# Spreading maxima over the partitions: TensorE for the first graph and the weights, one DMA for each later pair

## The edit

For graph 0, each partition's maximum is reduced to one column (`peak`); TensorE transposes that column and the two columns of weight sums, each broadcast to 128 columns, into `probs_ps`, and VectorE reduces from there. This comes after all but one of the products made ahead of the first step, and `scale` for graph 0 stands before the split of the last of them. Graph 1 keeps its copy and DMA. For each later pair, one copy lays both graphs' maxima, one DMA transposes both squares, and one reduction and one `scale` work on two columns. (New semaphores and the sizes of tiles are left out.)

```diff
@@ -231,7 +233,7 @@
 
         def scaled_at(i):
-            return {0: 2, NG: 4}.get(i, 2 * (i + 2))
+            return {0: 2, NG: 4, 1: 6}.get(i, 2 * (i // 2 + 3))
 
 
@@ -244,7 +246,8 @@
             return []
 
         def laid_in(p, last, g):
-            return [2 * of + side for of, side, j in peaks_in(p, last, g) if j == TILES // 2 - 1]
+            rounds = [(1, 1, 1)] if p == 0 and g == 1 else []
+            return rounds + ([(p + 2, 2 * (p + 1), 2)] if g == 3 * TILES - 1 and not last else [])
 
         EARLY = TILES
@@ -314,13 +317,11 @@
                 into = node_set(p, side)
                 sp.dma_start(nodes[into][:, 2 * j:2 * j + 2, :], x_v[2 * p + side, j]).then_inc(x_in[into][j], 16)
 
-            def spread_peaks(graph, rows):
-
-                sp.wait_ge(peaks_laid, graph + 1)
-                if graph > 0:
-
-                    sp.wait_ge(tops_made, graph)
-                sp.dma_start_transpose(spread16[:, 0:rows, :], peaks16[:, 0:rows * P]).then_inc(spread, 16)
+            def spread_peaks(nth, count):
+                sp.wait_ge(peaks_laid, nth)
+                sp.wait_ge(tops_made, nth)
+                sp.dma_start_transpose(spread16[:, 0:count, :], peaks16[:, 0:count * P]).then_inc(spread, 16)
 
             def transpose(p, v):
 
@@ -347,8 +348,8 @@
                                  nodes[made][:, 2 * j:2 * j + 2, :]).then_inc(stored[made][j], 16)
                 if exists(p, last, g - 1):
                     transpose(p, g - 1)
-                for graph in laid_in(p, last, g - 1):
-                    spread_peaks(graph, 1)
+                for nth, _, count in laid_in(p, last, g - 1):
+                    spread_peaks(nth, count)
                 if s == 1 and not last and t >= TILES // 2:
                     for side in range(2):
                         if p > 0:
@@ -385,8 +386,6 @@
             for t in range(ADJ_RING, FIRST_ADJ):
                 load_adj(0, t, t)
 
-            sp.wait_ge(sums_laid, L)
-            spread_peaks(0, 1 + L)
             for g in FIRST:
                 for n in range(2 * g - 2, 2 * g):
                     if 0 <= n < FIRST_ADJ:
@@ -489,6 +488,9 @@
 
                     r = g % RING
                     act.wait_ge(masked, p * STEPS + (g + 1))
+                    if p == 0 and g == 0:
+                        act.wait_ge(tops_made, 1)
                     if g > 0:
 
                         act.wait_ge(lows16_made, p * STEPS + g)
@@ -540,34 +542,35 @@
                 dve.wait_ge(x_in[held][j], 16 * (p // 2 + 1))
                 if p > 0:
 
-                    dve.wait_ge(tops_made, 2 * (p - 1) + side + 1)
+                    dve.wait_ge(peaks_laid, p)
                 nc.vector.tensor_reduce(out=peaks[:, side, j:j + 1],
                                         in_=nodes[held][:, 2 * j:2 * j + 2, :].rearrange("p a d -> p (a d)"),
                                         axis=AX.X, op=ALU.max, apply_absolute_value=True).then_inc(peaks_made, 1)
 
-            def lay_peaks(graph):
-
-                side = graph % 2
-                dve.wait_ge(peaks_made, 4 * graph + 4 if graph < 2 else 8 * (graph // 2) + 7 + side)
-                if graph > 0:
-
-                    dve.wait_ge(spread, 16 * graph)
-                nc.vector.tensor_copy(peaks16[:, 0:P].rearrange("p (j r) -> p j r", j=TILES // 2),
-                                      peaks[:, side, :, None].to_broadcast([P, TILES // 2, 2 * P // TILES])
+            def lay_peaks(nth, graph, count):
+                dve.wait_ge(peaks_made, 8 * (graph // 2) + 8)
+                if nth > 1:
+                    dve.wait_ge(spread, 16 * (nth - 1))
+                first = 0 if count == 2 else 1
+                nc.vector.tensor_copy(peaks16[:, 0:count * P].rearrange("p (s j r) -> p s j r", s=count, j=TILES // 2),
+                                      peaks[:, first:2, :, None].to_broadcast([P, count, TILES // 2, 2 * P // TILES])
                                       ).then_inc(peaks_laid, 1)
 
-            def scale(i, reach, layer, nth):
-
-
-                nc.vector.tensor_scalar(bound[:, i:i + 1], reach, top[:, 1 + layer:2 + layer], SMALLEST,
+            def scale(i, count, reach, layer, nth):
+
+                cols = slice(i, i + count)
+                nc.vector.tensor_scalar(bound[:, cols], reach, top[:, 1 + layer:2 + layer], SMALLEST,
                                         ALU.mult, ALU.max).then_inc(scale_step, 1)
                 dve.wait_ge(scale_step, 2 * nth + 1)
-                nc.vector.tensor_single_scalar(exponent[:, i:i + 1], bound[:, i:i + 1].bitcast(int32), EXPONENT,
+                nc.vector.tensor_single_scalar(exponent[:, cols], bound[:, cols].bitcast(int32), EXPONENT,
                                                ALU.bitwise_and).then_inc(scale_step, 1)
                 dve.wait_ge(scale_step, 2 * nth + 2)
-                nc.vector.tensor_scalar(z_up[:, i:i + 1].bitcast(int32), exponent[:, i:i + 1], -1.0, 268 * ONE_BIT,
+                nc.vector.tensor_scalar(z_up[:, cols].bitcast(int32), exponent[:, cols], -1.0, 268 * ONE_BIT,
                                         ALU.mult, ALU.add).then_inc(scaled, 1)
-                nc.vector.tensor_scalar(z_down[:, i:i + 1].bitcast(int32), exponent[:, i:i + 1], 1.0, -29 * ONE_BIT,
+                nc.vector.tensor_scalar(z_down[:, cols].bitcast(int32), exponent[:, cols], 1.0, -29 * ONE_BIT,
                                         ALU.mult, ALU.add).then_inc(scaled, 1)
 
             def layer_scale():
@@ -580,15 +583,16 @@
                 nc.vector.tensor_scalar(later_top[:, 2:3], later_top[:, 0:1], NORM_REACH, later_top[:, 1:2],
                                         ALU.mult, ALU.add).then_inc(later_tops, 1)
                 dve.wait_ge(later_tops, 3)
-                scale(NG, later_top[:, 2:3], 1, 1)
-
-            def graph_scale(graph):
-
-                dve.wait_ge(spread, 16 * (graph + 1))
-                nc.vector.tensor_reduce(out=bound[:, graph:graph + 1], in_=spread16[:, 0, :], axis=AX.X,
+                scale(NG, 1, later_top[:, 2:3], 1, 1)
+            def graph_scale(nth, graph, count):
+                cols = slice(graph, graph + count)
+                dve.wait_ge(spread, 16 * nth)
+                nc.vector.tensor_reduce(out=bound[:, cols], in_=spread16[:, 0:count, :], axis=AX.X,
                                         op=ALU.max).then_inc(tops_made, 1)
-                dve.wait_ge(tops_made, graph + 1)
-                scale(graph, bound[:, graph:graph + 1], 0, graph + 1)
+                dve.wait_ge(tops_made, nth + 1)
+                scale(graph, count, bound[:, cols], 0, nth + 1)
 
             def step(p, last, g):
                 s, t = g // TILES, g % TILES
@@ -644,13 +648,6 @@
                     r = u % RING
                     dve.wait_ge(y_made, p * STEPS + (u + 1))
                     nc.vector.bn_stats(stats[:, r, :], y[:, r, :]).then_inc(stats_made, 1)
-
-                if p == 0 and g == 0:
-                    dve.wait_ge(spread, 16)
-                    nc.vector.tensor_reduce(out=top[:, :], in_=spread16[:, :, :], axis=AX.X,
-                                            op=ALU.max).then_inc(tops_made, 1)
-                    dve.wait_ge(tops_made, 1)
-                    scale(0, top[:, 0:1], 0, 0)
 
                 if s == 0:
                     make_penalty(nc.vector, dve.wait_ge, p, 2 * t + 1, penalties)
@@ -662,12 +659,12 @@
                     nc.vector.bn_aggr(moments[:, r, :], stats[:, r, :]).then_inc(moments_made, 1)
                 for of, side, j in peaks_in(p, last, g):
                     chunk_peak(of, side, j)
-                for graph in laid_in(p, last, g):
-                    lay_peaks(graph)
+                for laid in laid_in(p, last, g):
+                    lay_peaks(*laid)
                 if p == 0 and g == 2:
                     layer_scale()
-                for graph in laid_in(p, last, g - 3):
-                    graph_scale(graph)
+                for laid in laid_in(p, last, g - 3):
+                    graph_scale(*laid)
                 projections(p, groups_of(last, g))
                 if exists(p, last, g):
 
@@ -680,16 +677,20 @@
                 projections(0, [group])
                 if group[0] == "xT":
                     chunk_peak(0, 0, group[1])
-            lay_peaks(0)
+            dve.wait_ge(peaks_made, TILES // 2)
+            nc.vector.tensor_reduce(out=peak[:, :], in_=peaks[:, 0, :], axis=AX.X, op=ALU.max).then_inc(peak_made, 1)
             dve.wait_ge(wc_arrived, 16 * L)
             nc.vector.tensor_reduce(out=sums[:, :], in_=wc_in, axis=AX.XY, op=ALU.add,
                                     apply_absolute_value=True).then_inc(sums_made, 1)
-            dve.wait_ge(sums_made, 1)
-            for layer in range(L):
-                nc.vector.tensor_copy(peaks16[:, (1 + layer) * P:(2 + layer) * P],
-                                      sums[:, layer:layer + 1].to_broadcast([P, P])).then_inc(sums_laid, 1)
```

(24 more changed lines are left out.)

## The computation

```python
x = node_fts                                     # (8, 1024, 256)
mask = rel_edges == 0                            # (8, 1024, 1024), int32 in
for k in range(2):
    q = einsum('bnd,fd->bnf', x, Wq[k]) + bq[k]
    kk = einsum('bnd,fd->bnf', x, Wk[k]) + bk[k]
    scores = einsum('bof,bif->boi', q, kk) / SCALE
    attn = where(mask, 0.0, softmax(where(mask, -1e10, scores), axis=2))
    ctx = einsum('boi,bid->bod', attn, x)
    ctx = einsum('bnd,ed->bne', ctx, Wc[k])
    x = layer_norm(x + ctx, ln_g[k], ln_b[k])
```

## Baseline

| what | before |
|---|---|
| time, median of 3 | 773.51 us |
| profiled execution, time / span | 772.98 / 771.2 us |
| PE busy | 737.5 us (96%) |
| DVE (VectorE) busy | 666.2 us (86%) |
| POOL (GpSimd) busy | 463.7 us (60%) |
| ACT (ScalarE) busy | 386.2 us (50%) |
| chain that ended last: PE / DVE / issue / ACT / DMA | 71 / 10 / 6 / 5 / 4% |
| of that chain, DMA spread<-peaks | 3% |

### One profiled run, no edit

The page is one execution under the profiler, slowest core; times in us unless marked ns, Lnnn a source line. Parts: engine busy times, 40 slices in busy tenths (PEclk is TensorE's granted clock), DMA queues, the critical chain, the costliest instruction groups (busy, mean ns, idle before and its releaser), DMA issues.

```text
span 771.2 us, 14766 instructions
## 1 busy us (share of the span) xinstructions
PE 737.5 (96%) x5278; PEld 634.5 (82%) x5278; DVE 666.2 (86%) x1500; ACT 386.2 (50%) x582; POOL 463.7 (60%) x780
## 2 busy tenths in 40 slices
PE   8589999999999999999999999999999999999994
PEld 7467888887888888888888888888788888888873
DVE  6599889988999888998899988998899988888775
ACT  3255554544554545554455555454445454554541
POOL 5638666555666665655565665655565656565676
PEclk9799999999999999999999999999999999999999
DMA  8595895546997679453999588554699854546664
GB/s 305 163 246 112 173 189 131 110 98 158 226 237 166 133 192 190 84 109 88 234 222 226 111 174 185 134 109 99 148 233 237 165 106 86 105 89 103 130 137 96
DMA packets 295817, 120.31 MB, mean 156 GB/s; under 512 B 270016, under 2 KB 287424, under 8 KB 295744
## 3 DMA queue, kind: packets, MB, share of 16 engines
q1 hardware_dynamic: 295520, 118.84, 72.1%
q0 software_dynamic: 224, 0.53, 0.2%
HBM read 43.52 MB, written 8.39 MB: 67 GB/s over the span
## 4 chain that ended last, share of the span: by engine, by line
PE 71%; DVE 10%; issue 6%; ACT 5%; DMA 4%; SPq 2%; POOL 2%; DVEq 0%; ACTq 0%
PE proj_ps L721 18%; PE ctx_ps L821 11%; PE ctx_ps L823 11%; PE ctx_ps L822 11%; PE scores_ps L800 6%; PE scores_ps L801 6%; PE scores_ps L803 6%; DVE masked_scores L611 3%; DMA spread<-peaks 3%; PE proj_ps L763 3%; ACT halves L505 2%; DVE halves L675 2%; DMA landing<-halves 2%; ACT probs_ps L495 1%; SPq L331 1%
## 5 line engine op out<-in xcount | busy, mean ns | idle before, releaser
L495 ACT ACTIVATE probs_ps<-masked_scores,neg_max 128x1024 f32<-128x1024 f32 x128 | 143.1, 1118 | 339.1 <-DVE neg_max L611 339.1
L821 PE MATMUL ctx_ps<-z,landing 128*128 128x256 f16 x1024 | 279.8, 273 | 3.2 <-DVE y L633 1.8
L822 PE MATMUL ctx_ps<-z,landing 128*128 128x256 f16 x1024 | 279.1, 273 | 0.0
L823 PE MATMUL ctx_ps<-z,landing 128*128 128x256 f16 x1024 | 279.1, 273 | 0.0
L675 DVE SCALAR_TENSOR_TENSOR halves<-probs_ps,halves 128x1024 f16<-128x1024 f32 x128 | 156.7, 1224 | 24.3 <-ACT halves L505 21.5
L611 DVE CUSTOM_DVE_ANT_0 masked_scores<-scores_ps,penalty 128x1024 f32<-128x1024 f32 x128 | 156.4, 1222 | 11.9 <-PE scores_ps L803 3.4
L432 POOL TENSOR_TENSOR var_eps<-moments,eps 128x1 f32<-128x1 f32 x126 | 23.9, 189 | 234.7 <-DVE moments L662 234.7
L505 ACT ACTIVATE halves<-probs_ps 128x1024 f16<-128x1024 f32 x128 | 130.0, 1016 | 7.4 <-DMA landing<-halves 7.2
L821 PEld LDWEIGHTS ctx_ps<-z,landing 128*128 128x128 f16 x1024 | 100.0, 98 | 28.1 <-issue 13.2
L800 PE MATMUL scores_ps<-k_high,q_high 128*128 128x512 f32 x256 | 112.0, 437 | 1.9 <-DVE neg_max L611 1.7
L823 PEld LDWEIGHTS ctx_ps<-z,landing 128*128 128x128 f16 x1024 | 100.2, 98 | 11.6
(11 more groups left out here) (102 smaller groups left out, 1222.7 us busy)
## 6 DMA issues: line engine op xcount, KB each, us to landing
adj_in<-in_adj SPq DMA_DIRECT2D x56, 512.0 KB, 4.7
nodes<-in_x SPq DMA_DIRECT2D x32, 256.0 KB, 3.7
out<-nodes SPq DMA_DIRECT2D x32, 256.0 KB, 4.8
nodes<-in_adj SPq DMA_DIRECT2D x8, 512.0 KB, 7.1
landing<-halves SPq DMA_TRANSPOSE x128, 4.5
landing<-in_L_gnn_Wc SPq DMA_DIRECT2D x2, 256.0 KB, 5.6
landing<-in_L_gnn_Wq SPq DMA_DIRECT2D x2, 128.0 KB, 5.1
landing<-in_L_gnn_Wk SPq DMA_DIRECT2D x2, 128.0 KB, 5.1
```

The lines of the kernel that those rows point to most:

```text
L495: nc.scalar.activation(probs_ps[:, :], masked_scores[:, :], ACT.Exp, bias=neg_max[:, r:r + 1], scale=-1.0, accum_out=row_sum[:, r:r + 1]). ...
L821: nc.tensor.matmul(ps, high, zz[:, i, 0, :], start=i == 0, stop=False)
L822: nc.tensor.matmul(ps, high, zz[:, i, 1, :], start=False, stop=False)
L823: done = nc.tensor.matmul(ps, low, zz[:, i, 0, :], start=False, stop=i == TILES - 1)
```

## On the chip

The kernel now needs 2.6% less time.

The changed kernel took 753.33 us (median of 6 runs, 752.53 to 754.57) against 774.15 us for the kernel before: ratio 0.9735, 95% interval 0.9719 to 0.9751, or 20.8 us less. In a second series it took 755.13 us (4 runs, 754.90 to 758.51) against 773.75: ratio 0.977, interval 0.9747 to 0.9793. The two intervals just overlap; in the two profiled executions of the changed kernel the difference lies ahead of the first step's mask, as the table by steps shows further down.

A forecast was written before the change was run, and what follows sets the result against it. The prediction took VectorE, not TensorE, to set the pace in both places: 773.5 less 8.5 (start) and 4 (later pairs) gives 761 us, range 756 to 766; faster by over 0.3% had chance 0.93.

The forecast's parts named there:

- Start, forecast 8.5 us: First step: penalty no longer waits for the first transposing DMA and begins 8.4 us earlier; 8.5 us kept in all.
- TensorE's full clock: First step: 128x256 products at full clock, 0.28 us instead of 0.41 after idling, give perhaps 1 us more.
- a later last split of q: Start: the last q split comes later, behind maximum and scales, and takes back about 0.5 us.
- Later pairs, forecast 4 us: Three later pairs: one DMA removes a wait, a copy and a scale; 1.2 us a pair counted, about 4 in all.
- some 3 us a pair: Later pairs: gain before discount, from the copy's wait (1.72 us), a second scale (about 0.9) and a copy.
- The discount: Later pairs: as TensorE is nearly full there, only 1.2 of some 3 us a pair counted.
- The way to a slower time: Adjacency arrivals and GpSimd's penalties hold first steps, TensorE's slack swallows later waits, transposes and q split add 2: 775.5 us; slower 0.03.

The follow-up runs named there:

- the start alone: Kernel before with only TensorE's transposes, the reduction from PSUM and the earlier scale; later graphs keep their own copy, DMA, reduction and scale: 765.45 us against 774.04.
- the waits of the pairs alone: Kernel before with a copy buffer, spread buffer and semaphore for each graph of a pair, no work dropped: 765.79 us against 774.04.
- both of them, nothing merged: Kernel before with the start of the change and separate buffers for a pair's graphs, no copies, DMAs or scales merged: 756.09 us against 773.75.

## Review

### Why the prediction was wrong in size

The main cause of the measured gain is that VectorE and SyncE, the engine that issues the DMAs, no longer wait for small transposing DMAs, which carry a maximum over the partitions. In the first step VectorE waited 7.31 us for one that landed 12.37 us after its issue; without it the step is 10.58 us shorter. In the three later pairs the second graph's copy and DMA waited for the first graph's, as they shared buffers; without these waits the stretch from the 24th to the 98th of the 128 steps, which holds all three, is 8.37 us shorter. The forecast was 761 us (756 to 766), a gain of 12.5; measured was 753.33, a gain of 20.8. The direction and the places were right, both terms were too small, and the reason for cutting the second one was wrong.

- **Start, forecast 8.5 us.** The mechanism was right: the first transposing DMA stood behind adjacency loads, and VectorE could not begin the first step's penalty (the term that masks scores) before it. With that DMA merely issued ahead of the last four of them (2 MB), it landed in 6.2 us instead of 12.37, the penalty began 6.3 us earlier, and the kernel took 764.97 us against 774.04. The term was mis-sized by 2 us. From the first step's mask (VectorE's pass over the scores) to the second step's the change saves 10.58 us: 8.56 up to the penalty (forecast 8.4), which follows the begin of the first mask by 1.14 us (17.38 to 18.52) instead of 9.70 (17.93 to 27.63), and 2.02 after it. What TensorE's full clock would give back was put at 1 us; with TensorE kept busy by filler products in its idle time of 9.26 us, its granted clock stayed at 1.00 instead of 0.53, and the rest of the step took 1.5 us less. A loss of 0.5 us was put on a later last split of q; it did not happen: that split stood at 16.72 us instead of 17.14, as two copies ahead of it on VectorE (0.46 and 0.36 us) were gone and TensorE no longer waited 0.86 us for VectorE there. Another 0.5 us goes with the penalty's shorter time (0.69 us instead of 1.31), which the forecast did not have; its cause stays open.
- **TensorE and the DMA as ways to transpose.** The three TensorE transposes ran from 13.81 to 14.30 us; the later transposing DMAs landed in 2.2 us at best, 2.5 at the median. The Trainium skill, VectorE: DVE Perf Modes, section The three transpose paths, gives 390 ns on TensorE and 1309 ns by DMA for a 128x128 bf16 square; the traces (fp32 on TensorE) agree in the order. An estimate from that page's figures puts the exchange at 0.9 us a square, 2.8 us for three. Most of what was won here was the place in the queue: with the DMA kept and only issued ahead of four loads, the first step was already 6.98 of the 10.58 us shorter.
- **The queue.** On one queue the small DMA landed at 26.44 us, right behind the last of the large loads issued ahead of it (at about 26.1), 12.37 us after its issue, and in 6.2 us with four loads fewer ahead. The Trainium skill, DMA: Bandwidth & Descriptors, section Queues, rings and completion order, says that each DMA engine consumes a ring's descriptors in order; this pair of runs agrees.
- **Later pairs, forecast 4 us.** This step failed. The forecast saw some 3 us a pair to be had, from the copy's wait (1.72 us), a second scale (about 0.9) and a copy, and then counted 1.2, since TensorE was nearly full. Measured were 8.37 us over three pairs, 2.8 each. The discount had no row behind it, and it was wrong: in the stretch of the three pairs TensorE was recorded as busy 420.55 of 425.56 us before and 417.19 of 417.19 after. Its 5.0 us of idle time went, and 3.4 us of its busy time with them, for the same 3037 instructions. So a busy share of 99% was no bound on what could be won. The chain of waits around the third pair, which went through VectorE and a DMA and not through TensorE, said so already.
- **What was in the 3 us.** Here the forecast was wrong about the cause too, and that the 3 us it saw lie near the 2.8 measured is in part luck. With separate buffers for the two graphs, and every copy, DMA and scale kept, the kernel took 765.79 us against 774.04, and the pairs' stretch took 417.18 us, just as with the change (417.19; before 425.56). So once the waits were gone the second copy and scale cost nothing that shows, as TensorE fills the stretch. The scale of 0.9 us that the forecast took from the chain, at 544.24, was moreover the first graph's; the second's reduction begins at 550.26. What the forecast had overlooked was SyncE: it stood 19.6 us in all at the second DMA's condition, with the transposed halves and the adjacency loads behind it. By steps, the one of the second copy, where VectorE waited, took 7.27 us before and 5.40 after, in each pair; the one three later, where the halves came late, 7.3 to 7.8 us instead of 6.17. The steps around them give back about 1.4 us in all. The two waits were removed together, so what each is worth alone was not measured.
- **The way to a slower time** that the forecast named was that adjacency arrivals and GpSimd's penalties would hold the first steps where they were, for 775.5 us. With the start alone moved, the kernel took 765.45 us against 774.04, so they did not.

The two parts add up within the scatter. With the start alone and with the waits of the pairs alone the kernel took 8.6 and 8.25 us less; from the first mask to the end they save 9.89 and 8.02 us, 17.9 of the 18.85 of the change; the missing 0.9 is the pairs' stretch of the run with the start alone, 426.47 us against 425.56. With both of them, nothing merged, 734.14 us are left from the first mask to the end, as with the change (734.42). Of the 20.8 us, 18.85 are thus explained. The other 2 are not: 0.55 lies ahead of the first mask in the two profiled executions, where the eight profiled executions of all kernels differ by up to 4 us, and the rest between these executions and the medians. In a second series the change measured 18.6 us.

### What to carry to other kernels

A small DMA can pay for what its queue holds ahead of it (12.37 us here, 6.2 with four loads fewer), and an issuing engine that waits on a condition holds back what it would issue next (5.4 us here): read that engine's waits, not only those of the compute engines. Before a gain is discounted because another engine is nearly full, look at which engine the chain of waits runs through in that stretch. A second buffer can be worth as much as merging the work; here, where TensorE set the length once the waits were gone, it was worth all of it.

### What the runs showed of the hardware

The first 20 us differ from execution to execution. Over the eight profiles, input came at 231 to 322 GB/s between 6 and 9 us, and the first mask began between 17.38 and 21.32 us. In four of them TensorE waited 2.2 to 2.4 us for rows of x near the start, and its granted clock then read 0.51 to 0.60 between 9 and 12 us, near the lower of its two levels; in the other four it read 1.00 there. In the changed kernel a later first mask goes into the time in full: 17.38 and 18.56 us in its two profiles, with spans of 751.8 and 753.1. The kernel before does not hide it either, as far as seen: in the run with separate buffers alone, which has the same first step, the first mask came 1.42 us later (19.35 against 17.93) and the second 1.65 us later (38.92 against 37.27).
